# Four graph layers on one core: new written orders for the LSTM units, and a first attention group that waits for less

## What was changed

The five tables are new. In the first nine units two units of a group of three change places (0, 2, 1; 3, 5, 4; 8, 6, 7). From unit 9 on the lanes are no longer in step: unit 10 is spread among the steps of 9, 11, 12 and 14, units 12 and 14 begin before it has ended, and 13 and 15 are the last two, whose events alternate from step 3 on. What depended on the old order moves along (the bank set of the row sums, the places of the weight chunks, the transfers behind the third load).

Attention's group 0 no longer waits for all norms. GpSimd copies it when all gate sums are there; `statistics_15` on GpSimd and `norm_15` on VectorE are issued inside group 0. The masks come behind the copy of group 0, the sums for A_hat behind the second half of the first soft, its scaling behind the sum of exps, the product behind the last probT of group 0, and L1145 before the reading of group 0's `back`; `attend` of group 0 waits for it. The late transfers wait for gate sums and not for norms.

```diff
 PE_ORDER = """
-gcn0_0 gcn0_1 gcn1_0 gcn1_1 gcn0_2 gcn2_0 gcn1_2 gcn3_0 gcn2_1 lstm0_0 gcn3_1 lstm1_0 lstm0_1 lstm1_1 gcn2_2 lstm2_0
-lstm0_15 lstm1_15 lstm2_15 lstm3_15 lstm4_15 lstm5_15 lstm6_15 lstm7_15 lstm8_15 lstm9_15 lstm10_15 residual_15
+gcn0_0 gcn0_2 gcn1_0 gcn1_2 gcn0_1 gcn2_0 gcn1_1 gcn3_0 gcn2_2 lstm0_0 gcn3_2 lstm1_0 lstm0_2 lstm1_2 gcn2_1 lstm2_0
+lstm5_11 lstm7_9 lstm1_10 lstm8_9 lstm6_11 lstm9_9 lstm2_10 lstm7_11 lstm10_9 lstm8_11 residual_9 lstm3_10 lstm9_11
+lstm1_15 lstm2_13 lstm10_14 lstm2_15 lstm3_13 residual_14 lstm3_15 lstm4_13 lstm4_15 lstm5_13 lstm5_15 lstm6_13
+lstm6_15 lstm7_13 lstm7_15 lstm8_13 lstm8_15 lstm9_13 lstm9_15 lstm10_13 lstm10_15 residual_13 residual_15
...
         CHUNK_BEHIND = {event: n for n, event in enumerate((
-            ("gcn", 1, 0), ("gcn", 1, 1), ("gcn", 2, 0), ("gcn", 3, 0), ("gcn", 2, 1), ("gcn", 3, 1),
-            ("gates", 1, 0), ("gates", 0, 1)))}
+            ("gcn", 1, 0), ("gcn", 1, 2), ("gcn", 2, 0), ("gcn", 1, 1), ("gcn", 3, 0), ("gcn", 2,
+            2), ("gcn", 3, 2), ("gcn", 2, 1)))}
...
-        SETS = {event: at % 2 for at, event in enumerate(order_of(PE_ORDER))}
+        SETS = {event: (at + 1) % 2 for at, event in enumerate(order_of(PE_ORDER))}
...
             for lane in range(1, LANES):
-                sp.wait_ge(x1_kept[lane], units_of(lane))
+                sp.wait_ge(gate_sums[lane], units_of(lane) * NGATE)
...
-            cycles(ORDER, do)
+            cycles(ORDER[:-1], do)
+            do_unit = do
+            def last_unit():
+                cycles(ORDER[-1:], do_unit)
...
-            for lane in range(LANES):
-                pool.wait_ge(x1_kept[lane], units_of(lane))
             def do(what, part, g, place):
                 if what == "copy":
+                    if isinstance(g, int) and g == 0:
+                        pool.wait_ge(x1_kept[0], 1)
+                        for lane in range(LANES):
+                            pool.wait_ge(gate_sums[lane], units_of(lane) * NGATE)
+                    if isinstance(g, int) and g == 2:
+                        for lane in range(LANES):
+                            pool.wait_ge(x1_kept[lane], units_of(lane))
                     wait_if(pool, x_turned, g)
                     nc.gpsimd.tensor_copy(xg, xcols(g)).then_inc(xg_copied, 1)
                     if isinstance(g, int) and g == 0:
+                        last_unit()
+                        mix_masks()
+                    if isinstance(g, int) and g == 2:
                         prepare()
...
             def do(what, part, g, place):
                 if what == "turned":
                     dve.wait_ge(xT_hi, g + 1)
                     nc.vector.tensor_tensor(xT_r[1], home("turn"), f32(xT_r[0]), ALU.subtract).then_inc(xT_lo, 1)
+                    if isinstance(g, int) and g == 0:
+                        cycles(ORDER[-1:], do_unit)
...
+                    if isinstance(g, int) and g == 0 and part == 1:
+                        hat_sums()
...
+                    if isinstance(g, int) and g == 0 and part == 1:
+                        hat_scaled()
                 if what == "add":
+                    if isinstance(g, int) and g == 0:
+                        hat_made()
...
                 if what == "scores":
                     if isinstance(g, int) and g == 0:
-                        pe.wait_ge(hat_turned, 1)
+                        banks_free(len(ORDER) + 1)
...
+                    if isinstance(g, int) and g == 0 and part == GB - 1:
+                        pe.wait_ge(xT_lo, 3)
+                        pe.wait_ge(hat_work_done, 6)
+                        pe.matmul(home("turn")[:, 0:P], ones_sq, diag, start=True, stop=True).then_inc(hat_product, 1)
                 if what == "attend":
+                    if isinstance(g, int) and g == 0 and part == 0:
+                        pe.wait_ge(hat_turned, 1)
```

312 lines of the change are left out of this document (156 added, 156 removed).

## What the kernel has to compute

```
# layer 1: two graph convolutions, then four LSTMs over windows of p = 1, 2, 3, 4 times
h = relu(adj @ (x @ Wg0 + bg0)); h = relu(adj @ (h @ Wg1 + bg1))
for p in 1..4:
    wins = h[:, :nw*p].reshape(B*nw, p, H)          # nw = T // p
    h, c = 0, 0
    for t in range(p):                              # gates i, f, g, o
        g = x_t @ Wih[p-1].T + h @ Whh[p-1].T + bias
        c = sigmoid(f)*c + sigmoid(i)*tanh(g);  h = sigmoid(o)*tanh(c)
    h_all[:, p-1::p] = last hidden state            # the next p reads what this one wrote
x = layernorm(x + h_all)
x = layernorm(x + masked_attention(x, Wqkv, adj))   # 4 heads
x = layernorm(x + batchnorm(relu(batchnorm(A_hat @ x @ W1.T + b1)) @ W2.T + b2))
      # A_hat = (adj + I) * dinv[:, None] * dinv[None, :], dinv = rsqrt(degree)
x = layernorm(x + sum_k (masked adj)_k @ (x @ W3[k]) + bias3)
```

## The kernel as it stood

| | us |
|---|---|
| median of 3 runs | 1487.8 |
| the profiled execution | 1485.09 |
| its span | 1483.4 |
| TensorE busy | 1379.5 (93%) |
| VectorE busy | 1127.7 (76%) |
| ScalarE busy | 1012.5 (68%) |
| GpSimd busy | 361.1 (24%) |

### One profiled run, no edit

One profiled execution on the slowest core, in us unless ns is written; L12 is line 12 of the kernel. 1 busy time (PEld: TensorE's weight loads), 2 busy tenths in 40 slices (PEclk: granted clock), 3 DMA queues, 4 the chain that ended last, 5 costly groups with the idle time before them and its releaser, 6 DMA issues.

```text
span 1483.4 us, 28781 instructions
## 1 busy us (share of the span) xinstructions
PE 1379.5 (93%) x9588; PEld 1127.3 (76%) x9588; DVE 1127.7 (76%) x2560; ACT 1012.5 (68%) x1957; POOL 361.1 (24%) x653
## 2 busy tenths in 40 slices
PE   5999999999999999999649999999997799799997
PEld 5889889988988998898547888888885555455554
DVE  3577977877787787778448999999998455677775
ACT  3677577667747765774428888888886466477776
POOL 0111111111111111211113454545454000122232
PEclk9899999999999999999879999999999799899999
DMA  2000000100010000000000000000000000122221
GB/s 109 1 1 15 29 1 1 30 15 1 3 41 1 1 28 16 0 2 21 11 0 15 23 22 22 28 21 21 23 26 23 22 0 0 36 86 85 92 89 53
DMA packets 19521, 37.66 MB, mean 25 GB/s; under 512 B 3312, under 2 KB 4848, under 8 KB 19312
## 3 DMA queue, kind: packets, MB, share of 16 engines
q1 hardware_dynamic: 19440, 36.60, 7.5%
HBM read 19.81 MB, written 16.78 MB: 25 GB/s over the span
## 4 chain that ended last, share of the span: by engine, by line
PE 76%; DVE 14%; ACT 6%; issue 2%; POOL 1%; DMA 0%; SPq 0%; ACTq 0%; POOLq 0%; DVEq 0%
PE banks L410 16%; PE banks L412 15%; PE banks L411 15%; PE banks L1535 6%; PE banks L1542 6%; PE banks L1458 4%; PE banks L1502 4%; ACT early_scratch L822 3%; PE banks L1452 2%; DVE x_all L525 2%; PE banks L1466 2%; PE banks L1446 2%; DVE consts L483 1%; DVE early_rounded L996 1%; DVE early_rounded L1005 1%
## 5 line engine op out<-in xcount | busy, mean ns | idle before, releaser
L410 PE MATMUL banks<-early_rounded 128*128 128x256 f32 (+3 forms) x1424 | 454.6, 319 | 42.2 <-DVE early_rounded L1046 26.5
L411 PE MATMUL banks<-early_rounded 128*128 128x256 f32 (+3 forms) x1424 | 452.7, 318 | 0.0
L412 PE MATMUL banks<-early_rounded 128*128 128x256 f32 (+3 forms) x1424 | 452.2, 318 | 0.0
L822 ACT ACTIVATE early_scratch<-banks,consts 128x256 f32<-128x256 f32 (+2 forms) x624 | 309.4, 566 | 108.0 <-PE banks L412 100.8
L410 PEld LDWEIGHTS banks<-early_rounded 128*128 128x128 f32 x1424 | 278.7, 196 | 64.7 <-issue 26.4
L411 PEld LDWEIGHTS banks<-early_rounded 128*128 128x128 f32 x1424 | 278.6, 196 | 15.0
L412 PEld LDWEIGHTS banks<-early_rounded 128*128 128x128 f32 x1424 | 278.8, 196 | 13.6
L686 POOL CAST early_rounded<-early_scratch 128x512 fp32r<-128x512 f32 (+2 forms) x160 | 88.7, 567 | 536.3 <-DVE early_scratch L1041 536.3
L775 ACT ACTIVATE attention_scratch<-banks 128x512 f32<-128x512 f32 x224 | 123.1, 597 | 47.4 <-PE banks L1458 40.5
L829 ACT ACTIVATE early_scratch<-early_scratch 128x512 f32<-128x512 f32 (+2 forms) x176 | 86.5, 518 | 55.9 <-DVE early_scratch L1032 44.1
L1041 DVE TENSOR_TENSOR early_scratch<-early_scratch 128x512 f32<-128x512 f32 (+2 forms) x176 | 92.0, 542 | 40.6 <-ACT early_scratch L829 36.5
(11 more groups left out here) (165 smaller groups left out, 2694.7 us busy)
## 6 DMA issues: line engine op xcount, KB each, us to landing
early_scratch<-in_x_dram SPq DMA_DIRECT2D x16, 512.0 KB, 3.5
x_away<-attention_scratch SPq DMA_DIRECT2D x32, 256.0 KB, 2.0
late_scratch<-x_away SPq DMA_DIRECT2D x32, 256.0 KB, 2.7
...
```

The costliest lines, as they stand in the source:

```text
L410: pe.matmul(out, wt[0], mv[0], start=start, stop=False)
L411: pe.matmul(out, wt[1], mv[0], start=False, stop=False)
L412: return pe.matmul(out, wt[0], mv[1], start=False, stop=stop)
L822: nc.scalar.activation(gate_f[lane][gate][:, 0:cols], bank(bank_set("lstm", n, unit), gate)[:, 0:cols], ACT.Tanh if gate == G else ACT.Sig ...
```

## On the chip

New time over old: 0.9928, so faster.

The changed kernel takes 1475.85 us (median, 1473.55 to 1479.63), beside 1486.78 (1485.61 to 1488.78) of the kernel before in the same runs: a ratio of 0.9928, with a 95% interval of 0.9912 to 0.9944. It is faster, as forecast, but by 10.9 us instead of 25, and 1475.85 lies above the range. The profiled execution took 1477.94 us (span 1476.2); that of before took 1485.1 (span 1483.4). The other executions of before on record, some fifty, took 1485.3 to 1491.0 us at mean clocks of 0.961 to 0.967; the profiled one, at 0.967, was the fastest of them all. This one of the changed kernel was slower than its median. So of the spans' difference only 7.2 us are left.

The account below looks back on a forecast made before the run. TensorE, busy 93% of the span, was taken as the bound, with gains only where it idles or clocks low. 19.3 + 4.6 + 1.5 = 25.4 us off the median 1487.8 gave 1462 us; 8-in-10 range 1451 to 1474.

Parts of the forecast that it names:

- part two: Units before the tail: restaggered lanes remove two joint boundaries costing 9.2 us; half was taken, 4.6 us saved.
- Part one: LSTM tail from 698 us: units 13 and 15 alternate, so TensorE's excess falls from 28.7 to 9.4 us, 19.3 saved.
- The last pairs: Alternating steps of units 13 and 15 at the LSTM's end: forecast to be 6.2 us apart.
- The two long waits: TensorE idle in the tail before step 4 (3.0 us) and step 7 (2.4 us), together 5.4 us of the new excess.
- doubled matmuls: Tail matmuls at double length behind long waits: 5.1 us in the kernel before, 2.0 us kept in the forecast.
- part one's excess: Tail time of the kernel before beyond full-clock matmuls and the 2.1 us behind the last one: 28.7 us.
- rival C: Unit 10 paces the dense lanes through in-order queues, TensorE idling over 5% from 560 to 700 us: 1502 us, chance 0.05.
- Part three: Last hidden state to first soft: VectorE's queue sets the start of keys, 16.3 us against 22.2, net 1.5 us saved.
- give-back: Attention work moved behind the first soft, including attend's wait for the last product: 4.4 of the 5.9 us saved return.
- A: Rival: clock and boundaries give nothing, all 5.1 us of doubled matmuls stay, VectorE's boundary work only moves: 1470 us, chance 0.18.
- B: Rival: everything overlaps, boundaries vanish whole, no doubled matmuls, VectorE's queue order costs nothing: 1454 us, chance 0.15.
- D: Rival: the attention half does nothing, a net of 0.9 us or less: 1463 to 1466 us, within the forecast's 0.60.

Follow-up runs that it names:

- norm14_late: Changed kernel with the norm of unit 14 moved on VectorE from before unit 15's hidden state of step 3 to behind unit 13's low part of step 4: 1470.35 us.
- att_only: Kernel before with only the attention part of the change, its five tables, chunk places and bank sets kept: 1487.64 us, ratio 0.9984 to the kernel before.
- first9_old: Changed kernel with units 0 to 8 back in the old order: 1477.21 us, ratio 0.9920 to the kernel before.
- edges_filled: Changed kernel with matmuls that nothing reads, put in two short TensorE waits at each of three unit boundaries: 1472.21 us, ratio 0.9893 to the kernel before.
- clock_held: Changed kernel with matmuls that nothing reads ahead of group 0's transposes (8) and keys (10) in the transition: 1474.18 us, ratio 0.9904 to the kernel before.
- lstm_only: Kernel before with the new order tables and its old attention part: 1484.99 us, ratio 0.9964 to the kernel before.
- before_filled: Kernel before with matmuls that nothing reads in its own waits, at four unit boundaries and three steps of unit 15: 1482.44 us, ratio 0.9954.
- turn_first: Changed kernel with group 0's turned remainder on VectorE and copies of groups 0 and 1 on GpSimd issued earlier in the transition: 1467.95 us, ratio 0.9862 to the kernel before.

## Review

### Why the prediction was wrong

The direction was right and the mechanism of the tail too. Against the sum of 25.4 us stand 7.2 between the two spans. The step that failed is part two, the units before; beside it several prices of the other two parts were too small, most of them read from one execution's clock. By steps, divided at 700 us:

**Part one, the tail: the mechanism right, two terms too small.** Forecast 19.3. Up to 700 us after had lost 7.4 us more of TensorE (58.5 against 51.1), and its last hidden state came 9.35 earlier, so the tail alone saved 16.8. The last pairs are 6.1 us apart (6.2 forecast), with unit 13's remainder right behind unit 15's cell:

```profile
731.78 0.43 DVE L1042 TENSOR_TENSOR early_scratch<-early_scratch 128x256 f32<-128x256 f32 x1 [1.47 <-ACT early_scratch L836]
735.47 0.42 DVE L1046 TENSOR_TENSOR early_scratch<-early_scratch 128x256 f32<-128x256 f32 x1
735.81 0.42 DVE L1060 TENSOR_TENSOR early_rounded<-early_scratch,early_rounded 128x256 fp32r<-128x256 f32 x1
737.88 0.43 DVE L1042 TENSOR_TENSOR early_scratch<-early_scratch 128x256 f32<-128x256 f32 x1 [0.15 <-ACT early_scratch L836]
```

(By the terms given for it, 5.70 and 0.43, the period is 6.13.) The two long waits were 4.58 and 1.77 instead of 3.0 and 2.4. The 3.0 was the old wait less unit 13's step 4, and left out VectorE's queue there, in which the norm of unit 14 stands; by norm14_late that is 1.0 us of the 1.6 too few, and the other 0.6 are open. The larger miss is the doubled matmuls. I kept 2.0 us of them; the clock cost 5.1 in the tail (3.4 from 700 to 720 us, 1.7 from 725 to 730, behind the two waits). I had kept so little because half clock did not follow the old wait of 3.48. In att_only, which has the old order too, it did follow the wait of 3.49 at that place (clock 0.53 from 745 to 752 us). So that row showed one execution's luck.

**Part two, the units before: the step that failed.** Forecast: 4.6 saved. Measured up to 700 us: 7.4 lost. The term stood on one execution's clock and on halving what I took for the cost of two boundaries; it also counts the wait before 699.36 us (1.44 us, 1.4 of it behind 698) that part one's excess has in it already. Of the 12.0 us of error, 4.4 came up to 480 us and are clock (4.9 more by it, 0.5 less idle), the same boundaries in another execution: att_only, with the old order, lost as much there as after did (17.0 us by the clock, where before lost 12.1), first9_old shows that the order of the first nine units is not the cause, and edges_filled that filling the waits takes the loss away. That part is luck: the profile of before had lost less than its kernel mostly does.

The other 7.6 lie between 480 and 700. There the clock cost 3.4 us and in before 3.8, so nothing was saved by it: the half clock at 560 went and one at 611 us came. Idle time was 10.6 instead of 7.3: the boundaries at 560 and 690 went, and the wait of 3.21 at unit 10's end, with smaller ones before and behind it, came. This is not chance. Up to 700 us TensorE idles 35.2 and 34.1 us in the two unfilled profiles with the old order (before, att_only), and 36.4 to 38.5 in the nine with the new one from unit 9 on. So the new order from unit 9 on costs 1 to 4 us there where 4.6 were to be saved. That it is unit 10's lane, which lies empty at its end, is read from where the waits stand; no run has the new order without the stretched unit. I had weighed whether unit 10 paces the others (rival C) and not this. What would remove it is open; moving its last hidden state did not.

**Part three, the transition: right that VectorE's queue sets its start, wrong in two prices.** Forecast 16.3 us to the first soft, measured 18.5. The keys began 8.75 us behind the last hidden state (9.1 forecast). From keys to soft it was 9.8 and not 7.2: TensorE did all of the keys, queries, values and scores at half clock, and with full clock there, in clock_held, it is 5.7. I had kept 7.2 because TensorE would have idled "about as long". But with the old attention part this stretch took 7.2, 9.6 and 9.3 us in before, lstm_only and before_filled, behind the same order of work; before's was again the execution in which half clock ended early. turn_first shows what else the queue held: 5.9 us less to the first soft. The give-back, 4.4 in the forecast, was 3.4 by `back` (of the gain of 3.7 us at the first soft 0.3 are left) and up to 2.4 after it. The rest of the kernel took 2.4 us more; with the old attention part that rest is 689.7 to 690.6 in three profiles, with the new one 691.6 to 694.0, so some of it belongs to the change. Net 2.1 lost in place of 1.5 saved.

**The sum.** 2.5 short in the tail, 12.0 in part two, 3.6 in the transition: with rounding 18.2, which is 25.4 less 7.2. Of these, 4.8 is that a good execution of before is set against a poor one of after (2.7 below its median as then known, 2.1 above), which leaves the 13.4 by which the median missed 1462.4. The 4.4 us of clock in part two are most of that 4.8, so what is left is the prices and the new order from unit 9 on, and not the luck of the two profiles.

**The rivals.** A came nearest. Its 5.1 us of clock in the tail are what was measured, its sentence that short waits can bring the clock down holds, and its boundaries gave nothing; but it had no cost for the new order before 700 us and none for the transition. Its sign, a clock below 0.9 over the LSTM's last 40 us, did not show (0.96), since the longer half clock lay just ahead of them; from 698 us on it is 0.90. The Trainium skill's rule that each burst after an idle gap starts slow (TensorE: Matmul & The Clock Gate, section "HAM oscillation — how this bites in real kernels"), which the forecast followed only in part, is borne out by the fills, with the exceptions of the last section. The waits in that page's own example are some 3 to 5 us; here one of 1.04 us was enough. B did not come about, and neither did C, though its sign was near: TensorE idled 4.8% between 560 and 700 us, and the sign was 5. D can't be told from the forecast's 1.5 us: att_only gained 0.2%, and the profile of after lost 2.1.
